# Rotary embedding with TensorE swapping the halves, and W_o quantised in the projection stage

## The chip, the cores and the metric

One Trainium2 chip, all 8 of its cores, one launch. Every core runs the same program on its own eighth of the query tokens. The metric is the device time of the slowest core in microseconds.

## The reference

A layer over x of 2048 tokens by 512 features: attention with 16 heads of 32, then a feed-forward block with int8 weights, each followed by an addition and a layer norm. What this change touches:

```python
def _ternary_dequant(w):                       # for w_q, w_k, w_v and w_o
    wg = w.reshape(O, I // 128, 128)
    scale = clip(mean(abs(wg), axis=-1), 1e-8)
    wn = wg / scale
    q = where(wn > 0.5, 1, where(wn < -0.5, -1, 0))
    return (q * scale).reshape(O, I)
def _apply_rope(x, cos, sin):                  # for q and k
    x1, x2 = x[..., :16], x[..., 16:]
    return concatenate([x1*cos - x2*sin, x1*sin + x2*cos], -1)
```

The rest is softmax(q k^T / sqrt(32), causal) v, then the product with the ternary w_o.

## The kernel before, in words

Three blocks run one after the other, each a hand-written program per engine with semaphores between them: `project_program`, `attention_program`, `feed_forward_program`. SP issues all DMAs in the order of its code.

**Projection.** The keys and values of all 2048 tokens are computed on every core in four blocks of 512 tokens, the queries for the core's own 256. `PRODUCTS` is the order: V0, V1, K0, Q0, K1, V2, K2, K3, V3, four products each. A product is 12 matmuls of 128x512 (each factor is split into a high and a low part, three of four combinations are used) into one of four PSUM banks. ACT copies it out (L522 for K and Q into `proj`, L514 for V). K and Q are then rotated: DVE swaps the halves of each head by a stream shuffle (`turn`, L642) and multiplies by the sine (L650; in six products POOL does that, L324), POOL multiplies by the cosine (L318), DVE adds the two (L661), ACT takes the high part (L534), POOL the low part (L338), and SP stores both to HBM. The two rotation buffers `proj` and `rotated` are used in turns, so the product after next waits for them.

Beside V2, K2, K3 and V3.1 run 64 units that find each query's largest score (`max_unit`): one or two matmuls (L433) and mask matmuls (L438) on PE into banks 4 to 7, one maximum on DVE (L669, L673). `BESIDE` says how many units go with which product; a unit's matmul waits until DVE has taken the unit before the last. After the last unit (`max_ready` at its full count) SP loads `q_diag` with 12 DMAs (L284), while PE does V3.2, V3.3 and the transposes of the maxima; after V3.3 SP loads two more blocks of keys (L98), and then the block ends for all engines.

W_o: after the last low part of K2 is out (`store_keys(2)`), SP loads it whole into `x_raw` (L265).

**Attention.** Four groups of heads by 16 key tiles: PE makes scores (L841, L846), ACT the exponential (L938), DVE adds (L962), PE multiplies by the values (L862). At the end of a group PE sums over keys (L871). Between them lie the four chunks of W_o: ACT takes magnitude and sign (L916, L920), PE means by a matmul with ones (L880), DVE scale and mask (L967, L970), POOL two products (L807, L810), ACT the high part (L924), DVE the low part (L975).

Of the kernel before, what the change touches and what calls it, by code (L numbers as in the profile page):

```python
# [15 lines left out]
P = 128  # L16
# [45 lines left out]
SINE_BY_POOL = [u for u, (kind, b, g) in enumerate(ROTATED) if kind == "k" and (b == 2 and g % 2 or b == NB - 1)]  # L62
# [6 lines left out]
BESIDE.update({("v", 2, 1): 5, ("v", 2, 2): 5, ("v", 2, 3): 6})  # L69
# [32 lines left out]
def project_program(nc, x_t, xq_t, w_t, rope, rope_q, hidden, parts, v_all, q_hi, q_lo, tail_rows, mask, ident16,  # L102
                    ident, ones, mean_of, wv_hi, wv_lo, wk_hi, wk_lo, xt_hi, xt_lo, q_diag, x_raw, ps, k_slots, k_loaded, q_loaded, wo_loaded):
# [7 lines left out]
    with ExitStack() as ctx:  # L111
# [84 lines left out]

        with nc.Block() as block:
            @block.sync
            def _(sp):
# [91 lines left out]
            def _(pool):  # L291
# [28 lines left out]

                def by_sine(u):
                    w, table = tokens(u)
                    pool.wait_ge(turn_done, u + 1)
                    nc.gpsimd.tensor_tensor(turned[:, u % 2, 0:w], turned[:, u % 2, 0:w], table[:, 1, :],  # L324
                                            ALU.mult).then_inc(sin_by_pool, 1)

                def low(u):
# [33 lines left out]
                for product in PRODUCTS:  # L361
                    u = TURN.get(product)
                    if u is not None:
                        by_cosine(u)
                        if u in SINE_BY_POOL:
                            by_sine(u)
# [7 lines left out]
            def _(pe):
# [8 lines left out]
                def part(product, k):  # L383
# [3 lines left out]
                    to = ps[:, NUMBER[product] % 4, :]  # L387
# [10 lines left out]
                def multiply(product):  # L398
                    kind, b, _ = product

                    at_least(pe, prod_copied, NUMBER[product] - 3)
# [3 lines left out]
                    for k in range(KC):  # L405
# [79 lines left out]
            def _(act):  # L485
# [22 lines left out]
                def copy_values(b, t):  # L508
# [5 lines left out]
                    nc.scalar.activation(v_all[:, b * TB + t, :], ps[:, r % 4, :], ACT.Copy).then_inc(prod_copied, 1)  # L514

                def copy(u):
# [811 lines left out]
```

## Time and profile before

| what | us |
|---|---|
| median of 3 runs | 342.4 (340.92 to 343.74) |
| profiled execution, its own time | 344.49 |
| span of its slowest core (core 1) | 342.7 |
| the other cores | 337.3 to 340.4 |
| projection, until the first score matmul on core 1 | 184.8 |
| attention, from there to the last sum over keys | 83.7 |
| rest, to the end of the span | 74.2 |

The trace is of one execution. Times in it run from the start of the span of core 1. Busy time of an engine in a stretch says how near it is to being the limit there; a wait in brackets behind a row is idle time of that engine just before it, with what ended it.

### The profile page before, as it was taken

What the parts mean: (1) busy time and instruction counts of PE and PEld (TensorE: products, weight loads), DVE (VectorE), ACT (ScalarE), POOL (GpSimd) and SP (SyncE); (2) the same over time, 40 slices, a digit from 0 to 9 for tenths busy, and PEclk for the clock granted to TensorE, in tenths of its full rate; (3) what the DMA queues carried; (4) which work ended last, traced back from release to release, by engine and by line L of the source; (5) the groups of instructions that cost most, each with busy time, mean ns of one, the idle gap of its engine ahead of it and who ended that gap; (6) DMA issues with size and microseconds to landing.
All of it is one profiled execution on the core that took longest, in us unless ns stands there. A gap on an engine that the chain in (4) does not pass through costs nothing. (4 is left out here: it accounts for less than half of the span.)

```text
span 342.7 us, 5359 instructions; the slowest of 8 cores (337.3 to 342.7 us)
## 1 busy us (share of the span) xinstructions
PE 285.7 (83%) x1988; PEld 216.7 (63%) x1988; DVE 240.8 (70%) x327; ACT 147.5 (43%) x247; POOL 129.2 (38%) x115
## 2 busy tenths in 40 slices
PE   0799999696389988897994997999989758999980
PEld 0377778575256666565773566666767347899970
DVE  0695789999999999995352599689899633551115
ACT  1875662266611131453243354456566043533320
POOL 2387476667610377884000043040311011442223
PEclk9999999989699999998597598799999896999996
DMA  6936431334340012295999399798600000000001
GB/s 87 304 131 142 165 123 64 123 122 147 127 154 2 0 64 92 92 233 228 202 203 214 91 262 263 208 254 202 139 3 3 0 0 0 2 0 2 0 3 61
DMA packets 19002, 38.65 MB, mean 113 GB/s; under 512 B 2336, under 2 KB 4384, under 8 KB 18848
## 3 DMA queue, kind: packets, MB, share of 16 engines
q1 hardware_dynamic: 18976, 38.31, 41.3%
q8 instruction: 16, 0.26, 0.3%
q14 instruction: 10, 0.08, 0.1%
HBM read 27.81 MB, written 8.91 MB: 107 GB/s over the span
## 5 line engine op out<-in xcount | busy, mean ns | idle before, releaser
L938 ACT ACTIVATE at_probs<-ps 128x1024 f32<-128x1024 f32 (+7 forms) x64 | 38.6, 624 | 30.5 <-PE ps L846 29.7
L962 DVE TENSOR_TENSOR at_acc<-at_probs,at_acc 128x960 f32<-128x960 f32 (+14 forms) x60 | 48.5, 809 | 4.2 <-ACT at_probs L938 0.4
L433 PE MATMUL ps<-q_diag,pj_k_hi 128*128 128x256 f32 (+8 forms) x100 | 31.5, 383 | 15.7 <-ACT q_diag L551 8.4
L673 DVE TENSOR_TENSOR pj_run_max<-ps,pj_run_max 128x960 f32<-128x960 f32 (+14 forms) x60 | 39.6, 683 | 6.9 <-PE ps L438 6.3
L433 PEld LDWEIGHTS ps<-q_diag,pj_k_hi 128*128 128x128 f32 x100 | 19.7, 207 | 23.1 <-ACT q_diag L551 8.8
L807 POOL TENSOR_TENSOR at_w_abs<-at_w_abs,at_w_scale 128x512 f32<-128x512 f32 x4 | 5.7, 1418 | 74.7 <-DVE at_w_abs L970 74.7
L318 POOL TENSOR_TENSOR pj_rotated<-pj_proj,pj_rope_t 128x512 f32<-128x512 f32 x16 | 22.9, 1432 | 26.7 <-ACT pj_proj L522 25.7
L395 PE MATMUL ps<-wv_hi,xt_hi 128*128 128x512 f32 x64 | 30.7, 480 | 2.0 <-DVE wv_lo L627 2.0
L395 PE MATMUL ps<-xt_hi,wk_hi 128*128 128x512 f32 x64 | 29.1, 454 | 3.9 <-ACT pj_proj L522 3.9
L1233 DVE SCALAR_TENSOR_TENSOR v_all<-ps,s_gu,v_all 128x256 f32<-128x256 f32 x16 | 7.7, 483 | 31.7 <-PE ps L1136 30.1
L661 DVE TENSOR_TENSOR pj_rotated<-pj_rotated,pj_turned 128x512 f32<-128x512 f32 (+1 forms) x20 | 27.8, 1390 | 2.7 <-POOL pj_turned L324 2.3
L1112 POOL TENSOR_TENSOR ff_fuse_lo<-v_all,ff_fuse_hi 128x256 fp32r<-128x256 f32 x16 | 15.0, 936 | 37.2 <-ACT ff_fuse_hi L1188 37.2
L395 PE MATMUL ps<-wv_hi,xt_lo 128*128 128x512 f32 x64 | 26.0, 406 | 0.0
L395 PE MATMUL ps<-wv_lo,xt_hi 128*128 128x512 f32 x64 | 26.0, 406 | 0.0
L395 PE MATMUL ps<-xt_lo,wk_hi 128*128 128x512 f32 x64 | 25.7, 402 | 0.0
L338 POOL TENSOR_TENSOR pj_k_lo<-pj_rotated,pj_k_hi 128x512 fp32r<-128x512 f32 x16 | 20.9, 1309 | 12.3 <-ACT pj_k_hi L534 12.3
L395 PE MATMUL ps<-xt_hi,wk_lo 128*128 128x512 f32 x64 | 25.6, 399 | 0.0
L296 POOL TENSOR_TENSOR v_all<-v_all,pj_run_max 128x512 f32<-128x512 f32 x12 | 17.2, 1433 | 19.2 <-DVE v_all L621 19.2
L862 PE MATMUL ps<-at_probs,v_all 128*32 128x256 f32 (+15 forms) x512 | 24.1, 309 | 0.0
L841 PE MATMUL ps<-q_diag,xt_hi 100*128 100x256 f32 x80 | 17.2, 348 | 7.8 <-DMA q_diag<-q_lo 5.0
L522 ACT ACTIVATE pj_proj<-ps 128x512 f32<-128x512 f32 (+1 forms) x20 | 10.9, 546 | 26.3 <-PE ps L395 26.3
L514 ACT ACTIVATE v_all<-ps 128x512 f32<-128x512 f32 x16 | 9.1, 592 | 28.3 <-PE ps L395 28.2
(163 smaller groups left out, 704.4 us busy)
## 6 DMA issues: line engine op xcount, KB each, us to landing
parts<-pj_k_hi SPq DMA_DIRECT2D x16, 256.0 KB, 2.0
parts<-pj_k_lo SPq DMA_DIRECT2D x16, 256.0 KB, 2.1
xt_hi<-parts SPq DMA_DIRECT2D x15, 256.0 KB, 5.8
xt_lo<-parts SPq DMA_DIRECT2D x15, 256.0 KB, 6.5
v_all<-w_t SPq DMA_DIRECT2D x12, 256.0 KB, 7.9
x_raw<-x_t SPq DMA_DIRECT2D x6, 512.0 KB, 4.9
w_i<-w_ffn SPq DMA_DIRECT2D x4, 768.0 KB, 7.7
wk_hi<-parts SPq DMA_DIRECT2D x9, 256.0 KB, 4.7
```

The source lines that it names most:

```text
L296: nc.gpsimd.tensor_tensor(w_abs[:, n % 4, :], w_abs[:, n % 4, :], w_sign[:, n % 4, :], ALU.mult).then_inc(quant_done, 1)
L318: nc.gpsimd.tensor_tensor(rotated[:, u % 2, 0:w], proj[:, u % 2, 0:w], table[:, 0, :], ALU.mult).then_inc(cos_done, 1)
L338: nc.gpsimd.tensor_tensor(to, rotated[:, u % 2, 0:w], hi.bitcast(F32), ALU.subtract).then_inc(split_lo, 1)
L395: last = nc.tensor.matmul(to, lhs, rhs, start=(k == 0 and n == 0), stop=(k == KC - 1 and n == 2))
L433: nc.tensor.matmul(to, keys, q_diag[:, g, n * heads:(n + 1) * heads, TQ - made:], start=True, stop=False)
L661: nc.vector.tensor_tensor(rotated[:, u % 2, 0:w], rotated[:, u % 2, 0:w], turned[:, u % 2, 0:w], ALU.add).then_inc(rope_done, 1)
L673: nc.vector.tensor_tensor(there, here, there, ALU.max).then_inc(max_taken, 1)
L841: nc.tensor.matmul(banks[:, h // 2, h % 2, :], k_slots[s % NS][0:NROW, h, (j % TB) * P:(j % TB + 1) * P], q_stack[0:NROW, g, h, :], start= ...
L862: last = nc.tensor.matmul(ps_y[rows, g % 2, 0, seen(e)], v_all[:, j, g * P + h * HD:g * P + (h + 1) * HD], probs[:, e % PR, h, seen(e)], s ...
L938: nc.scalar.activation(to, here[:, :, :, seen(e)], ACT.Exp, scale=SCALE).then_inc(exp_done, 1)
L962: nc.vector.tensor_tensor(a, p, a, ALU.add).then_inc(added, 1)
L1112: nc.gpsimd.tensor_tensor(fuse_lo[:, o % 2, :], fuse[:, o % 2, :], fuse_hi[:, o % 2, :].bitcast(F32), ALU.subtract).then_inc(fuse_lo_done, 1)
```

## The change

K and Q are rotated in another way. PE multiplies `proj` by a 128x128 float32 permutation matrix (`swap_rows`, made once by DVE from the identity) into PSUM bank 3, `TURN_BANK`; this stands in the next product, behind its second group of three matmuls. DVE multiplies the product by the cosine straight from its PSUM bank, and bank 3 by the sine. POOL adds the two. The products after V0 share three banks instead of four, and each waits also for the cosine of the product three back. The queries are placed one product earlier (at K1.1 and K1.2), and V2 has four units in each product instead of 0, 5, 5, 6.

The ternary form of W_o is computed in the projection: at K3.1, K3.2, K3.3 and V3.0 ACT takes magnitude and sign of one chunk behind that product's copy, PE makes the mean at the product's end in bank 3, DVE scales and masks at the start of the next, POOL multiplies. SP's order of DMAs is unchanged. In attention ACT takes the high part of each chunk, POOL the low part.

```diff
-SINE_BY_POOL = [u for u, (kind, b, g) in enumerate(ROTATED) if kind == "k" and (b == 2 and g % 2 or b == NB - 1)]
+RING = 3
+TURN_BANK = RING
...
-BESIDE.update({("v", 2, 1): 5, ("v", 2, 2): 5, ("v", 2, 3): 6})
+BESIDE.update({("v", 2, i): 4 for i in range(4)})
...
+        OUT_AT = {("k", 3, 1): 0, ("k", 3, 2): 1, ("k", 3, 3): 2, ("v", 3, 0): 3}
...
-                def by_cosine(u):
-                    w, table = tokens(u)
-                    kind, b, _ = ROTATED[u]
-                    pool.wait_ge(prod_copied, NUMBER[ROTATED[u]] + 1)
-                    if kind == "q":
-                        pool.wait_ge(rope_own_loaded, 16)
-                    else:
-                        pool.wait_ge(rope_loaded[b % 2], 16 * (b // 2 + 1))
-                    at_least(pool, split_lo, u - 1)
-                    nc.gpsimd.tensor_tensor(rotated[:, u % 2, 0:w], proj[:, u % 2, 0:w], table[:, 0, :],
-                                            ALU.mult).then_inc(cos_done, 1)
-                def by_sine(u):
-                    w, table = tokens(u)
-                    pool.wait_ge(turn_done, u + 1)
-                    nc.gpsimd.tensor_tensor(turned[:, u % 2, 0:w], turned[:, u % 2, 0:w], table[:, 1, :],
-                                            ALU.mult).then_inc(sin_by_pool, 1)
+                def add_parts(u):
+                    w, _ = tokens(u)
+                    pool.wait_ge(cos_done, u + 1)
+                    pool.wait_ge(sin_done, u + 1)
+                    nc.gpsimd.tensor_tensor(rotated[:, u % 2, 0:w], rotated[:, u % 2, 0:w], turned[:, u % 2, 0:w],
+                                            ALU.add).then_inc(rope_done, 1)
...
+                def quantise_out(n):
+                    pool.wait_ge(o_signed, n + 1)
+                    pool.wait_ge(o_mask_done, n + 1)
+                    nc.gpsimd.tensor_tensor(x_raw[:, n, :], wo_abs[:, n, :], x_raw[:, n, :], ALU.mult).then_inc(o_quantised, 1)
...
-                    at_least(pe, prod_copied, NUMBER[product] - 3)
+                    r = NUMBER[product]
+                    reused = max(n for n in range(r) if bank_of(n) == bank_of(r)) + 1
+                    at_least(pe, prod_copied, reused)
+                    at_least(pe, cos_done, sum(other in TURN for other in PRODUCTS[:reused]))
+                    before = TURN.get(PRODUCTS[NUMBER[product] - 1])
...
+                        if before is not None and k == 1:
+                            swap_halves(before)
...
+                        if product in OUT_AT and k == KC - 1:
+                            mean_out(OUT_AT[product])
...
+                def mean_out(n):
+                    pe.wait_ge(o_abs_done, n + 1)
+                    pe.wait_ge(sin_done, TURN.get(PRODUCTS[NUMBER["k", 3, 0] + n], 0) + 1)
+                    nc.tensor.matmul(ps[:, TURN_BANK, :], mean_of[:], wo_abs[:, n, :], start=True,
+                                     stop=True).then_inc(o_mean_ready, 1)
+                def swap_halves(u):
+                    w, _ = tokens(u)
+                    chunks = u - TURN["k", 3, 0]
+                    at_least(pe, o_signed, chunks)
+                    at_least(pe, o_mask_done, chunks)
+                    if u == 0:
+                        pe.wait_ge(swap_set, 1)
+                    pe.wait_ge(prod_copied, NUMBER[ROTATED[u]] + 1)
+                    at_least(pe, sin_done, u)
+                    nc.tensor.matmul(ps[:, TURN_BANK, 0:w], swap_rows[:], proj[:, u % 2, 0:w], start=True,
+                                     stop=True).then_inc(swapped, 1)
...
-                    if product in (("k", 1, 2), ("k", 1, 3)):
-                        place_queries(range(2 * i - 4, 2 * i - 2))
+                    if product in (("k", 1, 1), ("k", 1, 2)):
+                        place_queries(range(2 * i - 2, 2 * i))
...
+                    if product in OUT_AT:
+                        n = OUT_AT[product]
+                        act.wait_ge(wo_loaded, 16)
+                        nc.scalar.activation(wo_abs[:, n, :], x_raw[:, n, :], ACT.Abs, scale=2.0).then_inc(o_abs_done, 1)
+                        act.wait_ge(o_abs_done, n + 1)
+                        nc.scalar.activation(x_raw[:, n, :], x_raw[:, n, :], ACT.Sign).then_inc(o_sign_done, 1)
...
-                def turn(u):
+                def by_cosine(u):
+                    r = NUMBER[ROTATED[u]]
                     w, table = tokens(u)
                     kind, b, _ = ROTATED[u]
-                    dve.wait_ge(prod_copied, NUMBER[ROTATED[u]] + 1)
-                    at_least(dve, rope_done, u - 1)
-                    nc.vector.stream_shuffle(turned[:, u % 2, 0:w], proj[:, u % 2, 0:w], swap).then_inc(turn_done, 1)
-                    if u in SINE_BY_POOL:
-                        return
+                    dve.wait_ge(prod_copied, r + 1)
                     if kind == "q":
                         dve.wait_ge(rope_own_loaded, 16)
                     else:
                         dve.wait_ge(rope_loaded[b % 2], 16 * (b // 2 + 1))
-                    dve.wait_ge(turn_done, u + 1)
-                    nc.vector.tensor_tensor(turned[:, u % 2, 0:w], turned[:, u % 2, 0:w], table[:, 1, :],
-                                            ALU.mult).then_inc(sin_by_dve, 1)
-                def add_parts(u):
-                    w, _ = tokens(u)
-                    by_pool = sum(v <= u for v in SINE_BY_POOL)
-                    if u in SINE_BY_POOL:
-                        dve.wait_ge(sin_by_pool, by_pool)
-                    else:
-                        dve.wait_ge(sin_by_dve, u + 1 - by_pool)
-                    dve.wait_ge(cos_done, u + 1)
-                    nc.vector.tensor_tensor(rotated[:, u % 2, 0:w], rotated[:, u % 2, 0:w], turned[:, u % 2, 0:w],
-                                            ALU.add).then_inc(rope_done, 1)
+                    at_least(dve, split_hi, u - 1)
+                    at_least(dve, split_lo, u - 1)
+                    nc.vector.tensor_tensor(rotated[:, u % 2, 0:w], ps[:, bank_of(r), 0:w], table[:, 0, :],
+                                            ALU.mult).then_inc(cos_done, 1)
+                def by_sine(u):
+                    w, table = tokens(u)
+                    dve.wait_ge(swapped, u + 1)
+                    at_least(dve, rope_done, u - 1)
+                    nc.vector.tensor_tensor(turned[:, u % 2, 0:w], ps[:, TURN_BANK, 0:w], table[:, 1, :],
+                                            ALU.mult).then_inc(sin_done, 1)
...
+                def scale_and_mask_out(n):
+                    dve.wait_ge(o_mean_ready, n + 1)
+                    dve.wait_ge(o_sign_done, n + 1)
+                    nc.vector.scalar_tensor_tensor(x_raw[:, n, :], ps[:, TURN_BANK, :], W_EPS, x_raw[:, n, :],
+                                                   ALU.max, ALU.mult).then_inc(o_signed, 1)
+                    nc.vector.scalar_tensor_tensor(wo_abs[:, n, :], ps[:, TURN_BANK, :], W_EPS, wo_abs[:, n, :],
+                                                   ALU.max, ALU.is_lt).then_inc(o_mask_done, 1)
...
-SUM_AT = {3: 0, 9: 1, NJ + 9: 2, 2 * NJ + 9: 3}
-ABS_AT, SIGN_AT, QUANT_AT, HIGH_AT, LOW_AT = ({e + later: n for e, n in SUM_AT.items()}
-                                              for later in (-2, -1, 1, 4, 5))
+HIGH_AT = {NJ + 7: 0, NJ + 13: 1, 2 * NJ + 7: 2, 2 * NJ + 13: 3}
...
+                for g in range(1, G):
+                    for n in (HIGH_AT[e] for e in HIGH_AT if e // NJ == g):
+                        pool.wait_ge(wo_hi_done, n + 1)
+                        nc.gpsimd.tensor_tensor(wo_lo[:, n, :], w_dq[:, n, :], wo_hi[:, n, :].bitcast(F32),
+                                                ALU.subtract).then_inc(wo_lo_done, 1)
...
-                        high_weights(HIGH_AT[e])
-                    if e in ABS_AT:
-                        magnitude(ABS_AT[e])
-                    if e in SIGN_AT:
-                        sign(SIGN_AT[e])
+                        n = HIGH_AT[e]
+                        act.wait_ge(o_quantised, n + 1)
+                        nc.scalar.activation(wo_hi[:, n, :], w_dq[:, n, :], ACT.Copy).then_inc(wo_hi_done, 1)
...
-                def scale_and_mask(n):
-                    dve.wait_ge(sum_ready, n + 1)
-                    at_least(dve, scaled, n - 1)
-                    nc.vector.tensor_scalar(w_scale[:, n % 2, :], sum_bank(n), 1.0 / QGRP,
-                                            W_EPS, ALU.mult, ALU.max).then_inc(scale_done, 1)
-                    dve.wait_ge(scale_done, n + 1)
-                    nc.vector.scalar_tensor_tensor(w_abs[:, n % 2, :], w_abs[:, n % 2, :], 2.0, w_scale[:, n % 2, :],
-                                                   ALU.mult, ALU.is_gt).then_inc(mask_done, 1)
-                def low_weights(n):
-                    dve.wait_ge(w_hi_done, n + 1)
-                    nc.vector.tensor_tensor(wo_lo[:, n, :], w_abs[:, n % 2, :], wo_hi[:, n, :].bitcast(F32),
-                                            ALU.subtract).then_inc(w_lo_done, 1)
```

On PE, the end of K3.1 and the start of K3.2, before (`ps<-xt_hi,wk_hi` and the two behind it are a group of a product; L433 and L438 are a unit):

```order
L395 MATMUL ps<-xt_hi,wk_lo 128x512
L433 MATMUL ps<-q_diag,pj_k_hi 128x320 [waits pj_max_taken]
L438 MATMUL ps<-mask,ident16 128x4x16
L395 MATMUL ps<-xt_hi,wk_hi 128x512 [waits pj_w_lo_done,pj_prod_copied]
L395 MATMUL ps<-xt_lo,wk_hi 128x512
L395 MATMUL ps<-xt_hi,wk_lo 128x512
```

and now (L434 is the mean of W_o's first chunk, L447 the swap of K3.1):

```order
L399 MATMUL ps<-xt_hi,wk_lo 128x512
L465 MATMUL ps<-q_diag,pj_k_hi 128x320 [waits pj_max_taken]
L470 MATMUL ps<-mask,ident16 128x4x16
L434 MATMUL ps<-pj_wo_abs,mean_of 128x512 [waits pj_sin_done,pj_o_abs_done]
L399 MATMUL ps<-xt_hi,wk_hi 128x512 [waits pj_w_lo_done,pj_cos_done,pj_prod_copied]
...
L399 MATMUL ps<-xt_hi,wk_lo 128x512
L447 MATMUL ps<-pj_proj,pj_swap_rows 128x512 [waits pj_prod_copied,pj_sin_done,pj_o_mask_done,pj_o_signed]
```

A matmul that waits for ACT's magnitude now stands between two products, and one that waits for DVE's mask and sign inside the next.

On ACT, what follows the copy of K3.1 now (L554 the copy, L566 the high part of the product before, L642 constant rows that were there before):

```order
L554 ACTIVATE pj_proj<-ps 128x512 [waits pj_swapped,pj_prod_ready]
L566 ACTIVATE pj_k_hi<-pj_rotated 128x512 [waits pj_max_ready,pj_hi_stored0,pj_rope_done]
L636 ACTIVATE pj_wo_abs<-x_raw 128x512 [waits wo_loaded]
L638 ACTIVATE x_raw<-x_raw 128x512 [waits pj_o_abs_done]
L642 ACTIVATE xt_hi<-tail_rows 32x2048 [waits pj_tail_step]
```

The wait for W_o's load stood in the attention block before; it now stands behind the high part of K3.0 in ACT's queue.

On POOL, around the low part of K2.3 (the row with `lo_stored3`), before:

```order
L318 TENSOR_TENSOR pj_rotated<-pj_proj,pj_rope_t 128x512 [waits pj_split_lo,pj_rope_loaded1,pj_prod_copied]
L324 TENSOR_TENSOR pj_turned<-pj_turned,pj_rope_t 128x512 [waits pj_turn_done]
L338 TENSOR_TENSOR pj_k_lo<-pj_rotated,pj_k_hi 128x512 [waits pj_lo_stored3,pj_split_hi]
```

and now:

```order
L323 TENSOR_TENSOR pj_rotated<-pj_rotated,pj_turned 128x512 [waits pj_sin_done,pj_cos_done]
L337 TENSOR_TENSOR pj_k_lo<-pj_rotated,pj_k_hi 128x512 [waits pj_lo_stored3,pj_split_hi]
```

The low part of K2.3 stood behind the products of K3.0 by cosine and sine; it now stands behind the sum of K3.0, which needs K3.0's swap, a matmul inside K3.1.

## Rows read from the trace of the kernel before

**Rows 1.** Timeline of PE: V3.0 and V3.1 begin, the first scores.

```profile
152.10 0.47 PE L395 MATMUL ps<-wv_hi,xt_hi 128*128 128x512 f32 x1
...
154.94 0.39 PE L395 MATMUL ps<-wv_hi,xt_hi 128*128 128x512 f32 x1
...
184.80 1.22 PE L841 MATMUL ps<-q_diag,xt_hi 100*128 100x256 f32 x4 [5.04 <-DMA q_diag<-q_lo]
```

**Rows 2.** Windows: busy us of each engine in a stretch, granted clock, DMA.

```profile
51.00:95.30 44.30, 31.99 (x150) 25.71 (x149) 42.45 (x54) 21.40 (x36) 28.18 (x23) 0.88 0.33 117
```

**Rows 3.** Groups, projection: out<-in, shapes, count, busy us, mean ns, idle before.

```profile
L661 DVE TENSOR_TENSOR pj_rotated<-pj_rotated,pj_turned 128x512 f32<-128x512 f32 x16 | 23.4, 1464 | 2.7 <-POOL pj_turned L324 2.3
...
L650 DVE TENSOR_TENSOR pj_turned<-pj_turned,pj_rope_t 128x512 f32<-128x512 f32 x10 | 16.4, 1636 | 1.0
...
L642 DVE STREAM_SHUFFLE pj_turned<-pj_proj 128x512 f32<-128x512 f32 x16 | 11.8, 735 | 0.0
...
L621 DVE SCALAR_TENSOR_TENSOR v_all<-ps,v_all 128x512 f32<-128x512 f32 x12 | 8.1, 676 | 0.0
```

**Rows 4.** Waits of PE: for whom, us in total, times, longest.

```profile
PE ps L433 <- ACT q_diag L551: 8.4, 1, 8.4
```

**Rows 5.** Timeline of PE, 41 to 43 us: a float32 mean matmul.

```profile
41.14 1.02 PE L380 MATMUL ps<-v_all,mean_of 128*128 128x512 f32 x2
...
42.22 0.40 PE L395 MATMUL ps<-wv_hi,xt_lo 128*128 128x512 f32 x1
```

**Rows 6.** Timeline of PE: groups and units.

```profile
99.31 0.48 PE L395 MATMUL ps<-wv_hi,xt_hi 128*128 128x512 f32 x1
...
100.56 0.47 PE L395 MATMUL ps<-wv_hi,xt_hi 128*128 128x512 f32 x1
...
112.48 0.52 PE L433 MATMUL ps<-q_diag,pj_k_hi 128*128 128x384 f32 x2
...
113.68 0.51 PE L433 MATMUL ps<-q_diag,pj_k_hi 128*128 128x384 f32 x2
```

**Rows 7.** Timeline of ACT: start, us, line: copies of K0.0, V2.3, K2.3.

```profile
50.73 1.11 ACT L522 ACTIVATE pj_proj<-ps 128x512 f32<-128x512 f32 x2
...
110.81 0.60 ACT L514 ACTIVATE v_all<-ps 128x512 f32<-128x512 f32 x1 [6.21 <-PE ps L395]
...
133.66 0.60 ACT L522 ACTIVATE pj_proj<-ps 128x512 f32<-128x512 f32 x1 [5.67 <-PE ps L395]
```

**Rows 8.** Timeline of POOL: the low part of K2.3.

```profile
141.77 1.29 POOL L338 TENSOR_TENSOR pj_k_lo<-pj_rotated,pj_k_hi 128x512 fp32r<-128x512 f32 x1
```

**Rows 9.** Timeline of SP: W_o, q_diag, the last key loads.

```profile
143.45 0.43 SPq L265 DMA_DIRECT2D x_raw<-w_t  x1
...
168.04 5.20 SPq L284 DMA_DIRECT2D q_diag<-q_hi  x8
...
178.73 1.26 SPq L98 DMA_DIRECT2D xt_hi<-parts  x3
```

**Rows 10.** DMA issues: count, KB each, median us from issue to landing.

```profile
x_raw<-w_t SPq DMA_DIRECT2D x1, 1024.0 KB, 7.6
```

**Rows 11.** Timeline of PE in attention: means of W_o, waits, sums over keys.

```profile
193.47 2.06 PE L880 MATMUL ps<-at_w_abs,ones 128*128 128x512 f32 x2
...
210.75 1.21 PE L841 MATMUL ps<-q_diag,xt_hi 100*128 100x256 f32 x4 [1.84 <-ACT at_probs L938]
...
216.94 0.95 PE L871 MATMUL ps<-at_acc,ones 128*32 128x256 f32 x8
...
224.81 1.10 PE L880 MATMUL ps<-at_w_abs,ones 128*128 128x512 f32 x2
...
235.37 0.61 PE L871 MATMUL ps<-at_acc,ones 128*32 128x256 f32 x8
...
268.52 0.85 PE L871 MATMUL ps<-at_acc,ones 128*32 128x256 f32 x8 [2.46 <-DVE at_acc L962]
```

**Rows 12.** Waits of ACT from 200 to 270 us.

```profile
ACT wv_hi L924 <- POOL at_w_abs L810: 9.3, 4, 3.2
```

More of the change, by code:

```diff
@@ L102, in project_program @@
 def project_program(nc, x_t, xq_t, w_t, rope, rope_q, hidden, parts, v_all, q_hi, q_lo, tail_rows, mask, ident16,
-                    ident, ones, mean_of, wv_hi, wv_lo, wk_hi, wk_lo, xt_hi, xt_lo, q_diag, x_raw, ps, k_slots, k_loaded, q_loaded, wo_loaded):
+                    ident, ones, mean_of, wv_hi, wv_lo, wk_hi, wk_lo, xt_hi, xt_lo, q_diag, x_raw, o_quantised, ps, k_slots, k_loaded, q_loaded, wo_loaded):
     with ExitStack() as ctx:
@@ L371, in _ @@
                         low_tokens(4, range(2 * product[2], 2 * product[2] + 2))
+                    if product in OUT_AT:
+                        quantise_out(OUT_AT[product])
             @block.tensor
@@ L386, in part @@
                     out = slice(i * P, (i + 1) * P)
-                    to = ps[:, NUMBER[product] % 4, :]
+                    to = ps[:, bank_of(NUMBER[product]), :]
                     for n, (wp, xp) in enumerate(((0, 0), (0, 1), (1, 0))):
@@ L513, in copy_values @@
                         act.wait_ge(w_lo_done, NW)
-                    nc.scalar.activation(v_all[:, b * TB + t, :], ps[:, r % 4, :], ACT.Copy).then_inc(prod_copied, 1)
+                    nc.scalar.activation(v_all[:, b * TB + t, :], ps[:, bank_of(r), :], ACT.Copy).then_inc(prod_copied, 1)
                 def copy(u):
@@ L682, in negate_maxima @@
                                             negate=True).then_inc(neg_done, 1)
+                dve.wait_ge(consts, 2)
+                nc.vector.stream_shuffle(swap_rows[:], ident[:], swap).then_inc(swap_set, 1)
                 for n in range(NW + 1):
@@ L701, in _ @@
                     if before is not None:
-                        turn(before)
+                        by_cosine(before)
                         kind, _, g = PRODUCTS[r - 1]
@@ L708, in _ @@
                     if before is not None:
-                        add_parts(before)
+                        by_sine(before)
                     for m in units[half:]:
@@ L755, in attention_program @@
         inv, y = sb("inv", [P, TQ], F32), sb("y", [P, 2, TQ], F32)
-        w_abs, w_scale, w_sign = (sb("w_" + n, [P, 2, C], F32) for n in ("abs", "scale", "sign"))
         ps, ps_o = ps_all[:, 0:2 * S3, :], ps_all[:, 0:QT, :]
@@ L815, in low @@
                                             ALU.subtract).then_inc(y_lo_done, 1)
-                for e in range(NE):
-                    if e in QUANT_AT:
-                        quantise(QUANT_AT[e])
-                    g, i = divmod(e, NJ)
-                    if g and i == 11:
-                        low(g - 1)
+                for g in range(1, G):
[3 more added lines that the diff above has]
+                                                ALU.subtract).then_inc(wo_lo_done, 1)
+                    low(g - 1)
             @block.tensor
@@ L856, in values @@
                         at_least(pe, y_done, g - 1)
-                    if i == 0 and g:
-                        pe.wait_ge(scale_done, sum(v < e for v in SUM_AT))
                     for h in range(HG):
@@ L873, in sums @@
                     last.then_inc(sums_ready, 1)
-                def sum_magnitudes(n):
-                    pe.wait_ge(abs_done, n + 1)
-                    at_least(pe, scale_done, n)
-                    at_least(pe, y_done, sum_group(n))
-                    nc.tensor.matmul(sum_bank(n), ones[:], w_abs[:, n % 2, :], start=True,
-                                     stop=True).then_inc(sum_ready, 1)
                 for e in range(LEAD):
@@ L888, in _ @@
                     for e in range(pair, pair + LEAD):
-                        if e in SUM_AT:
-                            sum_magnitudes(SUM_AT[e])
-                    for e in range(pair, pair + LEAD):
                         values(e)
@@ L1273, in build @@
         project_program(nc, x_t, xq_t, w_t, rope, rope_q, hidden, parts, v_all, q_hi, q_lo, tail_rows, mask, ident16,
-                        ident, ones, mean_of, wv_hi, wv_lo, wk_hi, wk_lo, xt_hi, xt_lo, q_diag, x_raw, ps, k_slots, k_loaded,
+                        ident, ones, mean_of, wv_hi, wv_lo, wk_hi, wk_lo, xt_hi, xt_lo, q_diag, x_raw, o_quantised, ps, k_slots, k_loaded,
                         q_loaded, wo_loaded)
```

62 lines of the change are left out of this document (21 added, 41 removed).

## The prediction

> **What bounds the kernel now.** I read the granted clocks and spans first, then busy time by window, then the timelines of PE, DVE, ACT, POOL and SP round the edits, and the waits last. From 51 to 95 us DVE is the limit: busy 42.45 of 44.30 us while PE has 31.99 [rows 2]. It works on rotations there, and each of K costs a shuffle of 0.74, a sine of 1.64 and a sum of 1.46 [rows 3]. PE waits 8.4 us for it at the first unit, through the placed queries [rows 4]. From V2 to K3 both engines are nearly full. The end of the projection is set by V3.1, by the loads behind it and by the end of SP's list: V3.1 starts at 154.9, q_diag is asked for at 168.0, the last keys at 178.7, the first scores run at 184.8 [rows 1, 9]. In attention PE is the limit, with waits in it that W_o makes: ACT waits 9.3 us in four places for POOL's part of W_o [rows 12], and PE behind ACT [rows 11].
>
> **Prices.** A product is 12 matmuls: 154.94 - 152.10 = 2.84 us, 0.24 for one [rows 1]. The float32 mean of 128x512 with one such matmul fills 42.22 - 41.14 = 1.08, so the mean takes 0.84 [rows 5]; the swap has the same shape and type, so 0.84 too, and 0.42 for a Q product. A group of three matmuls with its unit takes 1.25 in V2 and 1.20 in K2 [rows 6]; since units shrink with the key tile I take 1.3, 1.17 and 1.05 as the means of V2, K2 and K3. For DVE's two products with a PSUM operand the nearest row is the one with the same operands, 0.68 [rows 3]; the sum of two SBUF tiles beside a busy POOL took 1.46. That is the bound below and above; I take 0.68, so 1.4 us for a K rotation on DVE in place of 2.9 to 3.8.
>
> The Trainium skill says why the two could differ (SBUF — State Buffer, Who interferes with whom): a DVE instruction with two SBUF inputs and a GpSimd one that reads SBUF exclude each other, one with a single SBUF input does not. By that rule the new products are free of POOL and 0.68 holds; the trace agrees so far, 0.68 for the row with a PSUM input against 1.46 and 1.64 for those with two SBUF inputs. Against the change speaks VectorE: DVE Perf Modes, the section on the TRN2 errata: a PSUM source has a fixed part of 120 cycles against 58. By it 40 products would cost 40 x 0.065 = 2.6 us more on DVE, an engine that is no longer the limit; the sum would stay.
>
> **Until K3.** ACT copies K0.0 at 50.73 as before and ends it at 51.3 [rows 7]. From there PE is the limit: swap 0.84, the rest of K0.1 1.42, K0.2 and K0.3 2 x 3.68, Q0 4 x 1.42 with swaps 0.84 + 3 x 0.42, K1 4 x 2.84 with 0.42 + 3 x 0.84. That is 31.7, so 83.0. In Q0 and K1 ACT has per product a copy, a high part, new tokens, the clearing or placing of queries; I add 2 us for PE's waits there: 85.0. The queries are placed by then, so the 8.4 us go. V2 takes 16 x 1.3 + 0.84 = 21.6, to 106.6 (before 110.8 [rows 7]); K2 16 x 1.17 + 3 x 0.84 = 21.2, to 127.8. PE runs at half clock for some us after an idle stretch (2.06 for a mean at 193.5, 1.10 at 224.8 [rows 11]); one such dip on the waits at K0 and Q0 is 1.2. So K3 starts at 129.0 instead of 133.7 [rows 7]: **-4.7**, between -2 and -7. What is hidden: POOL's sum and low part, 2.6 per product under 3.7 of PE; DVE's shuffle of the identity at the start.
>
> **K3 and V3.0, where W_o comes in.** Call the start of K3.0 zero. K3.0 takes 4 x 1.05 + 0.84 = 5.0. Its swap stands in K3.1 and ends at 7.9; DVE takes a maximum (0.6, less than the 0.68 of 512 columns) and the sine (0.7) behind the next unit, 9.7; POOL adds for 1.29, as long as its low part takes alone [rows 8], until 11.1. Only then may POOL make the low part of K2.3 (the order above), 1.29 [rows 8], 12.4. SP issues that store and then W_o at 12.8; it lands 7.6 later [rows 10], 20.4. Before, the same load was asked for at 143.45 [rows 9], 9.8 after K3.0 began, and nobody waited for it. Now ACT stands before it, with its copy of K3.2 behind, and PE stands before the mean. K3.1 is through on PE at 10.4; magnitude (0.6, like a copy of that shape [rows 7]) until 21.1: PE idles **10.7 us**. The mean, at half clock as in [rows 11], 1.7: 22.8.
>
> K3.2: 5.0, then again the chain copy 0.6, high part 0.6 (behind POOL's sum), magnitude 0.6, of which a unit hides 0.4 and the wait for POOL's sum adds 0.8: product and mean 8.2, plus 1.2 of half clock: 32.2. K3.3: 8.2, 40.4. V3.0: 2.84 + 0.84, chain 2.0, mean 0.9: 6.6, so V3.1 starts at 47.0, where before it was 154.9 - 133.7 = 21.2. **+25.8**; without the chain behind each copy it would be 4 less, with half clock throughout 3 more.
>
> **V3.1 to the first scores.** Before 184.8 - 154.9 = 29.9. From V3.1's start to q_diag's issue, which follows the last unit, 13.1 went by [rows 1, 9]. Its 12 matmuls are 2.84; a unit of 768 columns is 1.20 - 0.71 = 0.49 [rows 6], one of 256 I estimate at 0.35, 16 of them 5.6: 8.4 is the bound below. The keys' high parts, for which the second units wait, are ready when it starts now; I take 10.5, between 8.4 and the old 13.1. From q_diag's issue to the scores 16.8 before; SP's tail (V3.3 done 10.7 after that issue, two key loads, the end of the block) gives 15 as the nearer bound now that the keys are asked for earlier relative to it. 25.5: **-4.4**, between -1 and -7.
>
> **Attention.** Out go four means on PE (2.06, three near 0.95 net: 4.9), the waits behind ACT's high part (1.84 and the like in groups 1 and 2, 0.9 each, and 0.7 in the first group), and the half clock that follows the 1.84: the row behind it shows 1.21 for 0.74, until 217, some 3.3 us [rows 11]. Together 4.9 + 4.3 + 3.3 = 12.5. DVE loses 12 operations of 0.69 and POOL reads less beside its sums, 1 more: **-13.5**, between -10 and -15. A check: group 1 lasts 235.4 - 216.9 = 18.4 between its sums [rows 11]; less 0.95 and 0.9 it is 16.6, of which PE still fills nearly all. Feed-forward is untouched, 0.
>
> **Sum.** -4.7 + 25.8 - 4.4 - 13.5 = +3.2. The profiled execution took 344.5 (span 342.7 and 1.8 round it), so 347.7 on its scale; it stood 2.1 over the median of the three, and on the median's scale it is **345.6 us**.
>
> **Rivals.**
> 1. *W_o is there in time* (the other side: faster). If POOL's low part of K2.3 got out before K3.0's sum, or the load took 2 us in place of 7.6 and the dips stayed away, the 10.7 us shrink below 5. For it: SP asked 9.8 after K3.0's start before. Against: POOL's order and 1 MB of load. Without 7 us of the wait and 2 of clock it is 336.5. It decides once the wait is under 4 us. 0.15.
> 2. *Attention and V3.1 at full clock*: the waits go, PE never falls back, first scores find a warm array. Then attention gives 17 and V3.1 2 more: 340. 0.17.
> 3. *PE's added work bites in all products*: each swap waits for ACT's copy, the ones in Q0 and K1 most, so that nothing is won before K3, and the chain behind each copy takes 1.5 more: +4.7 + 4.5: 354. 0.20.
> 4. *The rotation stays with DVE and POOL*: should PSUM operands cost 1.4, DVE's K2 product is 3.4 of maxima + 2.8 = 6.2 over PE's 5.5: 8 x 0.7 more, 351. 0.08.
> 5. My forecast, 342 to 349: 0.40.
>
> **The numbers.** The forecast is the likeliest case; its own range is 342 to 349. The range of 8 in 10 leaves out half of rival 1 below 337 and half of rival 3 above 353: 337 to 353. About 1% (3.4 us) is what a measurement of this kernel can tell. Faster by that, under 339.0: rival 1 and a quarter of rival 2, 0.19. Within: the rest of rival 2 and 0.2 of mine, 0.34. Slower, over 345.8: 0.47.
>
> **What would show it.** The trace after should have the shuffles gone, DVE's cosine and sine near 0.68 each, the first unit near 85 us without the 8.4 us wait; W_o asked for near 142, landing near 149; PE idle some 10 us before the first mean of W_o with ACT's magnitude as what ended it; three more waits of 1 to 2 us before the next means; first scores near 198 to 200; attention near 70 us. The forecast is wrong if PE's idle time before the first mean is under 5 us, if V3.1 starts before 170, or if attention still takes over 75.

## The result and the profile after

The changed kernel took 370.69 us (median of 4 runs, 368.82 to 371.73) where the kernel before took 343.07 (340.92 to 343.96): a ratio of 1.0798, with an interval of 1.0761 to 1.0836. It is slower by 27.6 us. I had forecast 345.6 and given 353 as the upper end of the range, so the result lies 18 us above that end. Medians are of all executions; ratios are of fast ones alone, as in some executions of any of these kernels some cores show a lower granted clock and the time is longer, so the two need not agree to the microsecond.

The profiled execution after took 370.31 us and its slowest core is core 6, span 368.3; before it was core 1, span 342.7. First the page's slices (40 equal ones of 9.2 us, busy share in tenths; PEclk is the granted clock of TensorE):

```profile
PE   0899799699899998088689299998799984999991
PEclk9999999899999999678899869996756996999996
DMA  6928142335240012731159968999970000000001
```

The hole is at slice 17 (147 to 157 us), where PE falls to 0 while the DMA engines, at 7, bring in W_o and keys. A second weak place is in PEclk, 6, 7, 5, 6 in slices 28 to 31 (249 to 285 us): that lies in attention, where I had counted on a gain. The DMA engines are at 9 until 267 us, then at 7 and at 0.

I divided both spans at the same points, with the start of ACT's copy or of PE's first matmul as the mark:

| from / to | before, core 1 | after, core 6 | difference | forecast |
|---|---|---|---|---|
| start to K3.0 (copy of K2.3) | 133.7 | 135.0 | +1.4 | -4.7 |
| K3.0 to V3.1 | 21.3 | 50.2 | +29.0 | +25.8 |
| V3.1 to first scores | 29.9 | 26.7 | -3.2 | -4.4 |
| attention, to the last sum | 83.7 | 83.8 | +0.1 | -13.5 |
| last sum to the end | 74.2 | 72.5 | -1.7 | 0 |

The differences add up to the 25.6 us between the spans. So the loss arose where I had put it, and of the gains I set against it only the one behind V3.1 came. The slowest cores are not far from the others: at the median of all eight the same five differences are +1.4, +26.4, -2.1, -0.4 and -1.9.

**Before K3.** Two things hold this stretch up. The first comes before K0. PE waits for ACT's copy of V1.0 before it can begin V1.3:

```profile
43.86 0.50 PE L399 MATMUL ps<-wv_hi,xt_hi 128*128 128x512 f32 x1 [2.02 <-ACT v_all L546]
```

V1.3 goes into the bank of V1.0 now that the products have three banks; with four it did not. All eight cores of the changed kernel have this wait (0.45 to 2.70 us) and none has it in the kernel before. On core 6 seven of V1.3's matmuls then come 0.43 us apart in place of 0.23. ACT copies K0.0 at 52.97 us in place of 50.73 [rows 7].

The second is the rotation. The timeline of DVE (start, length, idle time before and what ended it) shows the pace of the K products:

```profile
61.92 0.69 DVE L685 TENSOR_TENSOR pj_rotated<-ps,pj_rope_t 128x512 f32<-128x512 f32 x1 [2.81 <-POOL pj_k_lo L337]
62.53 0.68 DVE L693 TENSOR_TENSOR pj_turned<-ps,pj_rope_t 128x512 f32<-128x512 f32 x1
66.01 0.69 DVE L685 TENSOR_TENSOR pj_rotated<-ps,pj_rope_t 128x512 f32<-128x512 f32 x1 [2.80 <-POOL pj_k_lo L337]
```

and that of POOL, the other half of the ring:

```profile
59.26 1.29 POOL L323 TENSOR_TENSOR pj_rotated<-pj_rotated,pj_turned 128x512 f32<-128x512 f32 x1 [2.32 <-DVE pj_turned L693]
60.52 1.27 POOL L337 TENSOR_TENSOR pj_k_lo<-pj_rotated,pj_k_hi 128x512 fp32r<-128x512 f32 x1
63.35 1.28 POOL L323 TENSOR_TENSOR pj_rotated<-pj_rotated,pj_turned 128x512 f32<-128x512 f32 x1 [1.56 <-DVE pj_turned L693]
64.59 1.28 POOL L337 TENSOR_TENSOR pj_k_lo<-pj_rotated,pj_k_hi 128x512 fp32r<-128x512 f32 x1
```

The prices are those I took: a cosine and a sine of 0.69 and 0.68 us, a sum and a low part of 1.28 each. But the period is 66.01 - 61.92 = 4.09 us. DVE's cosine of a product waits 2.8 us for POOL's low part, because `rotated` has two buffers and POOL makes the low part of the last product only behind the sum of this one. Cosine, sine, sum, low part and again the cosine form a ring through two engines: 0.6 + 0.7 + 1.25 + 1.3 is nearly all of the 4.09. DVE is idle for most of it and POOL for over a third. PE runs ahead of the ring through K0 and then waits for it at the swaps of Q0, for DVE's sine to free bank 3 (waits of PE from 53 to 95 us: total, times, longest):

```profile
PE ps L447 <- DVE pj_turned L693: 3.5, 4, 2.1
```

**W_o.** When SP asks for W_o, and the timeline of ACT from 149 us on, where it meets the new load:

```profile
148.13 0.43 SPq L276 DMA_DIRECT2D x_raw<-w_t  x1
...
156.87 0.63 ACT L636 ACTIVATE pj_wo_abs<-x_raw 128x512 f32<-128x512 f32 x1 [9.70 <-DMA x_raw<-w_t]
...
164.84 0.60 ACT L554 ACTIVATE pj_proj<-ps 128x512 f32<-128x512 f32 x1 [4.75 <-PE ps L399]
165.77 0.63 ACT L566 ACTIVATE pj_k_hi<-pj_rotated 128x512 fp32r<-128x512 f32 x1 [0.34 <-POOL pj_rotated L323]
166.31 0.61 ACT L636 ACTIVATE pj_wo_abs<-x_raw 128x512 f32<-128x512 f32 x1
```

and that of PE, the four means:

```profile
157.55 2.08 PE L434 MATMUL ps<-pj_wo_abs,mean_of 128*128 128x512 f32 x2 [12.04 <-ACT pj_wo_abs L636]
166.98 1.87 PE L434 MATMUL ps<-pj_wo_abs,mean_of 128*128 128x512 f32 x2 [1.93 <-ACT pj_wo_abs L636]
176.34 1.12 PE L434 MATMUL ps<-pj_wo_abs,mean_of 128*128 128x512 f32 x2 [1.91 <-ACT pj_wo_abs L636]
184.70 1.12 PE L434 MATMUL ps<-pj_wo_abs,mean_of 128*128 128x512 f32 x2 [1.99 <-ACT pj_wo_abs L636]
```

PE idles 12.04 us before the first mean (9.2 to 12.0 over the cores) and 1.9 to 2.0 before each other: 17.9 us in four waits. The second row of ACT shows what the 1.93 are: from 164.84 a copy, a high part and a magnitude stand one behind the other before PE gets its mean at 166.98. Between the means lie 9.4, 9.4 and 8.4 us.

**Attention.** The windows between the sums over keys (columns: window, its length, busy time of PE, PEld, DVE, ACT and POOL with instruction counts, granted clock, DMA share, GB/s), first of before on core 1, then of after on core 6, then of after on core 0:

```profile
184.80:216.90 32.10, 29.54 (x268) 20.99 (x272) 22.77 (x27) 15.66 (x26) 6.63 (x4) 0.71 0.83 209
216.90:235.40 18.50, 17.62 (x242) 12.84 (x238) 15.71 (x21) 11.14 (x20) 4.20 (x3) 0.98 0.92 234
235.40:253.50 18.10, 17.21 (x242) 12.74 (x238) 16.59 (x23) 11.28 (x21) 4.21 (x3) 1.00 0.46 107
253.50:268.50 15.00, 12.57 (x196) 9.45 (x188) 14.24 (x22) 7.32 (x14) 0.96 (x1) 1.00 0.01 3
```

```profile
212.00:233.90 21.90, 21.90 (x264) 17.08 (x268) 15.45 (x21) 12.83 (x20) 0.00 (x0) 0.85 0.78 175
233.90:254.00 20.10, 17.95 (x237) 13.59 (x232) 15.06 (x20) 11.41 (x20) 4.55 (x3) 0.88 1.04 231
254.00:280.50 26.50, 24.47 (x236) 18.39 (x232) 14.08 (x19) 11.28 (x19) 3.79 (x3) 0.63 0.79 170
280.50:295.80 15.30, 13.87 (x196) 10.27 (x188) 13.45 (x20) 7.16 (x13) 1.29 (x1) 0.91 0.01 2
```

```profile
209.80:243.50 33.70, 33.68 (x267) 25.60 (x271) 15.61 (x21) 13.12 (x20) 0.00 (x0) 0.50 0.84 201
243.50:260.80 17.30, 17.30 (x236) 13.23 (x232) 14.69 (x19) 11.06 (x19) 3.96 (x3) 0.92 0.88 199
260.80:276.90 16.10, 16.10 (x237) 12.45 (x233) 14.40 (x19) 11.21 (x20) 3.90 (x3) 1.00 0.72 169
276.90:291.70 14.80, 12.60 (x196) 9.48 (x188) 14.05 (x22) 7.32 (x14) 0.74 (x1) 1.00 0.01 2
```

On core 6 the gain is there at first: group 0 lasts 21.9 us in place of 32.1. It is then given back: 1.6 us in group 1, at a granted clock of 0.88 against 0.98, and 8.4 in group 2, at 0.63 against 1.00. The timeline of PE shows what comes ahead of the low clock:

```profile
250.01 1.22 PE L863 MATMUL ps<-q_diag,wk_lo 100*128 100x256 f32 x4 [2.15 <-DMA wk_lo<-parts]
...
263.27 1.22 PE L863 MATMUL ps<-q_diag,xt_lo 100*128 100x256 f32 x4 [2.03 <-DMA xt_lo<-parts]
```

Twice PE, now faster, arrives before the keys have landed, and both times its next four matmuls take 1.22 us where they take 0.71 to 0.74 at full clock: the lower of the two clock levels (1.2 GHz). The DMA share is 1.04 in group 1, and on this core a key load takes a median of 10.4 to 13.4 us from issue to landing where it took 4.7 to 7.9. These loads share the engines with four of 768 KB for the feed-forward, as they did before.

Core 0 loses the gain in another way. After its wait of 6.8 us for the queries (5.2 to 7.5 on the other cores) it has no wait for keys in any group, but its clock is 0.50 through the whole of group 0, which lasts 33.7 us with PE busy throughout, and its key loads take a median of only 5.3 to 8.7 us to land; groups 1 to 3 are then 17.3, 16.1 and 14.8, each 0.2 to 2.0 below before.

The other six cores go the way of core 6. Their group 0 lasts 21.7 to 22.6 us and their group 2 24.8 to 28.4, at a granted clock of 0.58 to 0.69, and each waits 2.0 to 3.1 us in all for keys. In the kernel before no core waits for keys inside attention. Taking the time between first scores and last sum on all eight cores, before has 79 to 84 us (median 82.1) and after 78 to 84 (median 81.9).

### The profile page after: what moved, and what is told of

Read it like the earlier page. It is cut to its first block and busy times, and to the rows that moved or that the text cites. A ratio compares the mean times of both kernels' runs of the same rounds, so it can differ in the third digit from the quotient of the medians.

```text
span 368.3 us, 5432 instructions; the slowest of 8 cores (358.7 to 368.3 us)
## 1 busy us (share of the span) xinstructions
PE 305.4 (83%) x2028; PEld 228.8 (62%) x2028; DVE 199.3 (54%) x291; ACT 150.6 (41%) x247; POOL 114.4 (31%) x109
## 5 line engine op out<-in xcount | busy, mean ns | idle before, releaser
L932 ACT ACTIVATE at_probs<-ps 128x1024 f32<-128x1024 f32 (+7 forms) x64 | 39.7, 624 | 45.3 <-PE ps L868 41.9
L954 DVE TENSOR_TENSOR at_acc<-at_probs,at_acc 128x960 f32<-128x960 f32 (+14 forms) x60 | 44.5, 741 | 13.2 <-ACT at_probs L932 10.2
L323 POOL TENSOR_TENSOR pj_rotated<-pj_rotated,pj_turned 128x512 f32<-128x512 f32 (+1 forms) x20 | 23.5, 1173 | 80.0 <-DVE pj_turned L693 80.0
L399 PE MATMUL ps<-wv_hi,xt_hi 128*128 128x512 f32 x64 | 31.7, 496 | 3.4 <-ACT v_all L546 2.0
L399 PE MATMUL ps<-xt_hi,wk_hi 128*128 128x512 f32 x64 | 32.9, 513 | 0.0
L842 POOL TENSOR_TENSOR wv_lo<-x_raw,wv_hi 128x512 fp32r<-128x512 f32 x4 | 6.4, 1609 | 75.4 <-ACT wv_hi L936 75.4
L554 ACT ACTIVATE pj_proj<-ps 128x512 f32<-128x512 f32 (+1 forms) x20 | 11.1, 553 | 40.9 <-PE ps L399 40.9
L881 PE MATMUL ps<-at_probs,v_all 128*32 128x256 f32 (+15 forms) x512 | 25.7, 325 | 0.0
L399 PE MATMUL ps<-xt_lo,wk_hi 128*128 128x512 f32 x64 | 25.6, 399 | 0.0
L465 PEld LDWEIGHTS ps<-q_diag,pj_k_hi 128*128 128x128 f32 x100 | 18.9, 190 | 10.7 <-issue 3.4
L1207 DVE SCALAR_TENSOR_TENSOR v_all<-ps,s_gu,v_all 128x256 f32<-128x256 f32 x16 | 7.7, 484 | 31.5 <-PE ps L1110 29.9
L863 PE MATMUL ps<-q_diag,xt_hi 100*128 100x256 f32 x80 | 18.3, 366 | 6.7 <-DMA q_diag<-q_lo 6.7
L307 POOL TENSOR_TENSOR v_all<-v_all,pj_run_max 128x512 f32<-128x512 f32 x12 | 17.0, 1415 | 21.7 <-DVE v_all L659 21.6
L447 PE MATMUL ps<-pj_proj,pj_swap_rows 128*128 128x512 f32 (+1 forms) x40 | 20.2, 590 | 3.7 <-DVE pj_turned L693 3.5
L685 DVE TENSOR_TENSOR pj_rotated<-ps,pj_rope_t 128x512 f32<-128x512 f32 x16 | 11.0, 688 | 20.9 <-POOL pj_k_lo L337 15.6
## 6 DMA issues: line engine op xcount, KB each, us to landing
xt_hi<-parts SPq DMA_DIRECT2D x15, 256.0 KB, 10.4
```

The costliest lines, as they stand in the source:

```text
L307: nc.gpsimd.tensor_tensor(w_abs[:, n % 4, :], w_abs[:, n % 4, :], w_sign[:, n % 4, :], ALU.mult).then_inc(quant_done, 1)
L323: nc.gpsimd.tensor_tensor(rotated[:, u % 2, 0:w], rotated[:, u % 2, 0:w], turned[:, u % 2, 0:w], ALU.add).then_inc(rope_done, 1)
L399: last = nc.tensor.matmul(to, lhs, rhs, start=(k == 0 and n == 0), stop=(k == KC - 1 and n == 2))
L447: nc.tensor.matmul(ps[:, TURN_BANK, 0:w], swap_rows[:], proj[:, u % 2, 0:w], start=True, stop=True).then_inc(swapped, 1)
L465: nc.tensor.matmul(to, keys, q_diag[:, g, n * heads:(n + 1) * heads, TQ - made:], start=True, stop=False)
L863: nc.tensor.matmul(banks[:, h // 2, h % 2, :], k_slots[s % NS][0:NROW, h, (j % TB) * P:(j % TB + 1) * P], q_stack[0:NROW, g, h, :], start= ...
```

## The experiments

Four kernels ran beside the kernel before, which took 344.57 us (median of 7 runs) on that chip. The times of the changed kernel are of the earlier comparison (370.7), so differences against it are read from the stages, not from the totals.

### The rotation alone

```
 in the changed kernel:
-OUT_AT = {("k", 3, 1): 0, ("k", 3, 2): 1, ("k", 3, 3): 2, ("v", 3, 0): 3}
+OUT_AT = {}
 and the attention part of the kernel before, with its W_o work
```

> The change's rotation (swap on PE, products on DVE, sum on POOL) with W_o made in attention as in the kernel before. Theory A (the loss sits in W_o's new place; the rotation by itself neither wins nor loses, since DVE's cosine of one product waits for POOL's low part of the one before, 4.09 us per K product in K0 and K1): 343 +- 4 us, K3.0 starting at 133 to 136 us. Rival B (PE's 16.8 us of swaps bite wherever PE is the limit): 350 or more. Rival C (my prediction's account: 4.7 us won before K3 and more behind it): 337 or less.

Measured: 349.05 us (348.09 to 349.98), ratio 1.0148, interval 1.0089 to 1.0207. It falls between the two theories. Before K3 it is as A says: K3.0 starts at 131.4 to 134.5 us over the cores, neither won nor lost. (The swaps are 15.1 us of PE's work, not the 16.8 of B: those of the four Q products are half as wide.) But K3 and V3.0 take longer, here in a window over just these products, before (core 1, first row) and the rotation alone (core 5, second fence):

```profile
133.70:154.90 21.20, 19.90 (x104) 14.27 (x103) 19.67 (x32) 9.84 (x12) 17.27 (x14) 1.00 0.55 164
```

```profile
134.50:159.00 24.50, 24.50 (x115) 16.43 (x114) 15.64 (x28) 9.94 (x12) 12.49 (x10) 1.00 0.50 130
```

PE has no idle time left there, at full clock, and is busy 24.5 us in place of 19.9 (the five swaps of K2.3 to K3.3 are 5 x 0.84 = 4.2 of it). Before, PE had 1.3 us of idle time there, which took in part of that. So in this stage B is right: PE is the limit and the swaps cost time, 3.1 us from K3.0 to V3.1, most of what the whole kernel lost (some 5 us). Rival C, my own account of a gain of 4.7 us before K3, is refuted.

### W_o alone

```
 in the kernel before:
+RING = 3
+TURN_BANK = RING
-                    to = ps[:, NUMBER[product] % 4, :]
+                    to = ps[:, bank_of(NUMBER[product]), :]
+                        if product in OUT_AT and k == KC - 1:
+                            mean_out(OUT_AT[product])
 with the W_o steps of the changed kernel on ACT, DVE and POOL, and its attention part
```

> The rotation of the kernel before with W_o made ternary during K3 and V3, three banks for the products and one for the mean. Theory A: W_o is asked for at 143.5 and lands near 151, PE idles some 8 us before the first mean, then the chain copy, high part, magnitude stands before three more means; in attention the work that left is not won, because the transfers of keys and feed-forward weights end no earlier. 362 to 370 us. Rival B (the loss needs both parts together; without the swap's chain W_o costs only the one wait): 350 to 355, with attention shorter by 10 or more.

Measured: 367.17 us (366.36 to 367.58), ratio 1.0672, interval 1.0601 to 1.0743: what A expects, and far from B. PE waits before the four means (timeline of PE, core 5):

```profile
155.41 2.08 PE L445 MATMUL ps<-pj_wo_abs,mean_of 128*128 128x512 f32 x2 [8.11 <-ACT pj_wo_abs L634]
164.74 1.12 PE L445 MATMUL ps<-pj_wo_abs,mean_of 128*128 128x512 f32 x2 [1.61 <-ACT pj_wo_abs L634]
172.24 1.13 PE L445 MATMUL ps<-pj_wo_abs,mean_of 128*128 128x512 f32 x2 [2.48 <-ACT pj_wo_abs L634]
179.71 1.12 PE L445 MATMUL ps<-pj_wo_abs,mean_of 128*128 128x512 f32 x2 [3.58 <-ACT pj_wo_abs L634]
```

The first wait is 8.1 us. On this core K3.0 starts at 137.7, W_o is asked for 10.3 us later, at 148.0, and lands after 6.7. From K3.0 to V3.1 it takes 40.8 to 44.2 us over the cores (median 42.6), 21 more than before. Attention takes a median of 81.1 us, so the work that left it wins 1 us at most. The place of W_o carries most of the loss, with or without the swap. Alone the two parts cost 3 and 21 us in this stage; the changed kernel lost 26 there (47.7 at the median), so some 2 us come only from the two together.

### W_o asked for ahead of the stores of K2

```
-                store_keys(2)
-
                 wait_low_tokens(sp, 4)
                 sp.dma_start(x_raw[:], w_t[G - 1]).then_inc(wo_loaded, 16)
+                store_keys(2)
```

> The changed kernel with one edit: SP asks for W_o before it stores the keys of block 2, not behind them. Theory A: W_o is there when ACT comes to it, the 12.0 us wait of PE before the first mean falls to under 3 and the later three stay: 370.7 - 10 = 360 to 362. Rival B (what PE waits for there is the chain of ACT, POOL and DVE, not the load): 367 to 371.

Measured: 363.73 us (358.27 to 366.52), ratio 1.0493, interval 1.0368 to 1.0618. SP's load of W_o and its means on PE, core 6:

```profile
134.93 0.33 SPq L275 DMA_DIRECT2D x_raw<-w_t  x1
...
148.26 1.12 PE L434 MATMUL ps<-pj_wo_abs,mean_of 128*128 128x512 f32 x2 [2.23 <-ACT pj_wo_abs L636]
156.29 1.19 PE L434 MATMUL ps<-pj_wo_abs,mean_of 128*128 128x512 f32 x2 [1.92 <-ACT pj_wo_abs L636]
165.60 1.13 PE L434 MATMUL ps<-pj_wo_abs,mean_of 128*128 128x512 f32 x2 [1.91 <-ACT pj_wo_abs L636]
172.63 1.12 PE L434 MATMUL ps<-pj_wo_abs,mean_of 128*128 128x512 f32 x2 [1.99 <-ACT pj_wo_abs L636]
```

The load is asked for at 134.93 and lands 8.2 us later, 4.5 us before ACT comes to it at 147.6. The first wait falls from 12.0 to 2.2 us, and all four have the size of the chain. That is theory A; rival B is refuted as to the mechanism. By the medians the total came down by 7 us, by the ratios (1.0493 after 1.0798) by some 10, with an interval of 4 us either way, so it does not tell 7 from 10. The stage does: from K3.0 to V3.1 it shortened from a median of 47.7 to 39.1 us, 8.6. Most of that is the first wait, which falls from 10.1 to 2.2 us at the median of the cores. Attention took a median of 83. What is left in the stage over before is 18 us: four chains (8.1), five swaps and four means at 0.84 each (7.6), and some 2 us that I did not split up.

### POOL's low part ahead of the sum

```
-                    if u is not None:
-                        add_parts(u)
                     if pending is not None:
                         low(pending)
+                    if u is not None:
+                        add_parts(u)
```

> The changed kernel with one edit: POOL makes the low part of the last rotated product before it adds the parts of the next, not after. Theory A (the chain low part, cosine, sine, sum, low part sets the pace of K0, Q0 and K1): a K product takes 3.7 in place of 4.09 us there, K3.0 starts 4 to 6 us earlier, and as the low part of K2.3 gets out some 5 us earlier too, W_o is asked for earlier by as much: 358 to 363 us. Rival B (PE's own work and ACT's copies set the pace, POOL's order is covered): K3.0 starts where it did and the time is 365 to 371.

Measured: 361.44 us (359.11 to 363.13), ratio 1.0468, interval 1.0375 to 1.0562. The timeline of DVE at the same place as above, then SP's load of W_o and PE's first mean, core 1:

```profile
61.54 0.69 DVE L685 TENSOR_TENSOR pj_rotated<-ps,pj_rope_t 128x512 f32<-128x512 f32 x1 [1.32 <-ACT pj_proj L554]
63.15 0.69 DVE L693 TENSOR_TENSOR pj_turned<-ps,pj_rope_t 128x512 f32<-128x512 f32 x1 [0.92 <-PE ps L447]
65.16 0.69 DVE L685 TENSOR_TENSOR pj_rotated<-ps,pj_rope_t 128x512 f32<-128x512 f32 x1 [1.32 <-ACT pj_proj L554]
...
140.82 0.43 SPq L276 DMA_DIRECT2D x_raw<-w_t  x1
...
150.64 2.07 PE L434 MATMUL ps<-pj_wo_abs,mean_of 128*128 128x512 f32 x2 [8.15 <-ACT pj_wo_abs L636]
```

The period is 65.16 - 61.54 = 3.62 us in place of 4.09, and DVE waits for ACT's copy, no longer for POOL: now PE sets the pace, as I had assumed of the change itself (only the cosines of the last two K1 products still wait for POOL, 1.9 us each). K0.0's copy to K2.3's takes 78.2 us at the median, where it took 82.1 in the changed kernel and 82.9 before. So the 4.7 us I had counted on in these products were there, and two lines in the order of POOL's work hid 3.9 of them. The second effect: W_o is asked for 8.5 us after K3.0's start in place of 13.1, and PE's first wait is 6.0 us at the median in place of 10.1 (8.15 on core 1 here, 12.04 on core 6 of the changed kernel). Both are what A expects, and rival B falls.

## Why the prediction was wrong, step by step

**Prices: right.** Swap, mean, DVE's two products near 0.69, POOL's sum and low part at 1.28: all as taken. DVE's four cosines of Q (128x256) took 0.424 us each with a PSUM operand, and its four sines of Q before took 0.425 with both operands in SBUF. The Trainium skill gives a PSUM source a longer fixed part (VectorE: DVE Perf Modes, the section on the TRN2 errata), an estimate of 0.065 us per product by its cycles; these rows do not show it, and they decide. What the Trainium skill says under SBUF — State Buffer, Who interferes with whom agrees with the trace: for most of the new products POOL was idle, but two on core 6, and nine in the last experiment on core 1, ran beside a working POOL and took 0.68 to 0.69 too, where the sum of two SBUF tiles had taken 1.46 [rows 3].

**Until K3, -4.7: wrong, +1.4.** The failing step is "What is hidden: POOL's sum and low part, 2.6 per product under 3.7 of PE". I compared the busy time of an engine with the period and did not follow the ring of semaphores through it. POOL's 2.6 us are not hidden, since DVE's next cosine stands behind them; the last experiment shows it. Of the 6.1 us of miss, 3.9 are the ring. The other 2.2 lie in the step before it, "ACT copies K0.0 at 50.73 as before": I had put the loss of the fourth bank at nothing, and PE's wait before V1.3 is where it shows. The kernels with the rotation alone and with W_o alone have three banks too, and this wait on 13 of their 16 cores; no run changes the banks by themselves. Over the cores K0.0 is copied at 48.6 to 53.4 us after (median 52.9) and at 48.3 to 51.2 before (50.6).

**K3 and V3.0, +25.8: the mechanism right, its size +29.0** (+26.4 at the median of the cores). I had the order of the stores, the load asked for 12.8 us after K3.0's start (13.1), its landing time 7.6 (8.7), PE idle for 10.7 (12.0), the chain behind each copy. The term mis-sized is product and mean together: 9.4 (half clock included), 8.2 and 6.6 forecast, 9.4, 9.4 and 8.4 measured. PE is at half clock for part of each (granted 0.80 to 0.85 from 157.5 to 184.7 us), since each chain leaves it idle for 2 us again; I had let the half clock end after K3.2.

**V3.1 to first scores, -4.4: near, -3.2.**

**Attention, -13.5: wrong, +0.1, the largest miss.** My list of what PE would be spared was right, and in group 0 of core 6 it can be read: -10.2. But I took the sum from PE's work alone. The failing step is my check on group 1, "PE still fills nearly all". It held for group 1 itself (16.6 us forecast, 16.1 on cores 1, 5 and 7), but it did not ask when the keys for the next groups land. The waits of before in [rows 11] stood behind ACT; the DMA share of 0.92 in group 1 was in the window of before, and I did not weigh it. A faster PE meets transfers that fill the DMA engines and waits for keys; on core 6 two waits of 2 us were followed by the lower clock, and group 2 lasted 8 us longer, waits included.

No run moved the transfers, so this is read from the traces and not shown by an experiment. But the traces of all six kernels agree with it. On the 16 cores of the two kernels with W_o in attention PE never waits for keys there, and group 2 lasts 18.1 us. Of the 32 cores of the four kernels without it, 22 run group 0 in 22 to 23 us, all wait for keys later, and their group 2 lasts 24 to 29. The other 10 run group 0 at half clock in 33.7 us, never wait for keys, and their group 2 lasts 16.1 to 16.4. Either way attention takes about as long: the six kernels have medians of 81 to 83 us. One of my signs of a wrong forecast was attention over 75 us, and it came.

**Feed-forward, 0: -1.7.** From the last sum to the end 72.5 us against 74.2. Over the cores five of eight have 71.7 to 72.2 after, counted from the last matmul of the sums, and all have 73.7 or more before. Where this comes from I did not look into.

**The rivals.** The one on the slower side had nothing won before K3 and 1.5 us more per chain, 354 us; it had the right sign and the right place of the first miss, but not the reason: swaps waited for DVE's sine (3.5 us), hardly for ACT's copy (0.2). It kept the 13.5 us of attention like every other case. No case of mine let that gain fail, and that is most of why the range missed.

**What stays open.** Whether attention would keep its gain with the feed-forward's 3 MB loaded behind the keys, or with two of those loads in the idle stretch ahead of group 0, was not tried; nor was a magnitude of W_o ahead of ACT's copy, nor the two edits that each won several us (the early load and the order of POOL) together. No kernel was run that beats the one before. Why core 0, and nine cores of the experiments, stay at the lower clock for 33 us of busy PE is not settled, nor the 2 us that rotation and W_o cost only together.

## What to carry to other kernels

Work hidden by its amount may still set the pace by its place: where an engine's next step waits for another engine's last, follow the ring once round and add up its lengths, buffers counted, before calling it covered. A bank taken from a set of four has a ring of its own: look in every stage that uses the set, here also in one without rotation. When a stage gets faster on its bounding engine, take the next resource's share in the same window (here 0.92 for the DMA engines) and work out anew when its transfers land. And a load that a new consumer needs has to be moved in its queue with the consumer: one move in SP's order took the first wait from 12.0 to 2.2 us.

## What the runs showed of the hardware

On core 6 waits of 2.0 to 2.2 us in attention were each followed by matmuls at the lower clock, and group 2, with the second of them in it, had a granted clock of 0.63 and took 26.5 us in place of 18.1. I had counted half clock behind the idle 10 us, not behind waits as short as these. And the lower level can last with no idle time at all in it: 0.50 for 33.7 us with PE busy 33.68 on core 0, at the same stage in which core 6 had 0.85.
